# Combine weights of a mixture of experts: one SBUF row per expert, spread by a load, in place of a store to memory and loads from it

### Which function is being tuned?

```python
# x: 4 x 1024 x 128, after the attention; E = 8 experts, F = 256, K = 2
h = layernorm(x)
logits = einsum('th,eh->te', h, router_w)
topk_logits, topk_idx = top_k(logits, K)
probs = softmax(topk_logits)
combine = zeros((T, E)).at[arange(T)[:, None], topk_idx].add(probs)
hmid = gelu(einsum('th,efh->etf', h, w1) + b1[:, None, :])
y = einsum('etf,ehf->eth', hmid, w2) + b2[:, None, :]
x = x + einsum('eth,te->th', y, combine)
```

### Which lines change?

`combineT` becomes 8 rows of 512 (it was 32 rows of 128): four transposes, one for each tile of 128 tokens, write it, in place of one. The store to memory and `combine_dram` go. Each of the eight loads reads one row of `combineT`, in one SBUF partition, 128 times, and writes a copy to each partition of `combine_all`; all eight are issued one behind the other, with no wait between them.

Beside this the order of work is another. In the back half the transposes come ahead of expert 2's hidden products, the transposed attention product (`x1T_ps`, now in bank 4) moves behind expert 1, its sum into `acc` behind the first lower part, some weighings ahead of a lower part, and the banks of `h_ps` and the last `y_ps` are dealt out anew. In the front half (left out below) the start has 9 warming products for 7; the centred key weights are made ahead of the last four token transposes; the centred query and value weights, the router's and `q_ps` come earlier among the key products, with ScalarE's copies to match; and `x_boT` on GpSimd moves behind `x_hat`.

```diff
     AHEAD = 3
     COMBINE_AT = 2
     W_PARTS = 4
-    WARM = 7
+    WARM = 9
     WX = P + E
 
     with ExitStack() as ctx:
...
         gaps = sb("gaps", [P, OWN, E])
         tanh_gaps = sb("tanh_gaps", [P, OWN, E])
         combine = sb("combine", [P, E, OWN])
-        combineT = sb("combineT", [E * OWN, P])
+        combineT = sb("combineT", [E, HW])
 
 
         hidden_hi = sb("hidden_hi", [P, E, FC, HW], F32R)
...
         combine_all = sb("combine_all", [P, E, HW])
         weighted_y = sb("weighted_y", [P, E, HW])
         acc = sb("acc", [P, HW])
-        combine_dram = nc.dram_tensor("combine_dram", [E * OWN, P], F32, kind="Internal").ap()
 
         bank = [ctx.enter_context(nc.psum_tensor(f"bank{i}", [P, HW], F32)) for i in range(8)]
         center = center_router[:, 0:D]
...
         knT_ps, ksum_ps, kvT_ps = bank[1][:, 0:D], bank[0][:, 0:D], bank[6][:, 2 * P:2 * P + D]
         den_ps = [bank[4][:, 0:2 * P], bank[7][:, 0:2 * P]]
         w_x1_ps, w_x1T_ps = bank[1][:, D:D + WX], bank[1][:, 3 * P:3 * P + D]
-        x1_ps, x1T_ps = [bank[b][:, 0:WX] for b in (5, 0, 6, 3)], bank[2]
+        x1_ps, x1T_ps = [bank[b][:, 0:WX] for b in (5, 0, 6, 3)], bank[4]
         xn2T_ps = [bank[4][:, 0:2 * P], bank[7][:, 0:2 * P]]
         scratch = bank[7][:, 2 * P:4 * P].rearrange("p (n j e) -> p n j e", j=OWN, e=E)
         top8, at_least, above, gap1, key8, chosen = [scratch[:, n] for n in range(6)]
-        combT_ps = bank[7][0:E * OWN, 0:P]
-        h_ps = [[bank[1], bank[5]], [bank[0], bank[6]], [bank[3], bank[2]]]
+        combT_ps = bank[7][0:E, :]
+        h_ps = [[bank[1], bank[2]], [bank[5], bank[0]], [bank[6], bank[3]]]
         OUTPUTS = [(e, slice(0, HW)) for e in range(E - 1)]
         OUTPUTS += [(E - 1, slice(h * HW // 2, (h + 1) * HW // 2)) for h in range(2)]
-        y_ps = [bank[b] for b in (4, 7, 4, 7, 4, 7, 3, 2, 1)]
+        y_ps = [bank[b] for b in (4, 7, 4, 7, 4, 7, 6, 3, 1)]
 
         NAMES = """x_in wk_in w_attn_in small_in w1_in w2_in
             one_set filled row_set consts_set center_set ident_set masks_once masks_set
...
             sp.dma_start(w2_sb[:, :], w2T).then_inc(s["w2_in"], 16)
 
             sp.wait_ge(s["combT_done"], 1)
-            sp.dma_start(combine_dram, combineT[:, :]).then_inc(s["comb_stored"], 16)
-            sp.wait_ge(s["comb_stored"], 16)
             for e in range(E):
-                if e >= 2:
-                    sp.wait_ge(comb_in[e - 2], 16)
-                rows = combine_dram[e * OWN:(e + 1) * OWN, :].rearrange("(o j) p -> o (j p)", o=1)
-                sp.dma_start(combine_all[:, e, :], rows.broadcast_to([P, HW])).then_inc(comb_in[e], 16)
+                sp.dma_start(combine_all[:, e, :], combineT[e:e + 1, :].unsqueeze(1).broadcast_to([1, P, HW])).then_inc(comb_in[e], 16)
 
             for h, summed in enumerate(("halves_first", "halves_second")):
                 sp.wait_ge(s[summed], 1)
...
             dve.wait_ge(s["stats2_done"], 1)
             V.bn_aggr(moments2[:, 0, :], parts2[:, 0, :]).then_inc(s["moments2_done"], 1)
             scaled_queries(1)
+            dve.wait_ge(s["rstd2_done"], 1)
+            norm2(0)
             stats2(2)
             stats2(3)
             dve.wait_ge(s["stats2_done"], 3)
             V.bn_aggr(moments2[:, 2, :], parts2[:, 2, :])
             V.bn_aggr(moments2[:, 3, :], parts2[:, 3, :]).then_inc(s["moments2_done"], 1)
-            dve.wait_ge(s["rstd2_done"], 1)
-            norm2(0)
+            normed_lo(0)
+            dve.wait_ge(s["rstd2_done"], 2)
+            norm2(2)
             router_logits(0)
             dve.wait_ge(s["xn2_act"], 1)
             router_logits(1).then_inc(s["logits_done"], 1)
-            dve.wait_ge(s["rstd2_done"], 2)
-            norm2(2)
-            normed_lo(0)
             dve.wait_ge(s["xn2T_done"], 2)
             V.tensor_copy(xn2_hi[:, cols(2, 2)], xn2T_ps[1]).then_inc(s["xn2_hi_done"], 1)
             normed_lo(1)
...
             dve.wait_ge(s["tanh_done"], 1)
             V.scalar_tensor_tensor(combine[:, :, :].rearrange("p e j -> p j e"), tanh_gaps[:, :, :], 1.0, chosen,
                                    ALU.add, ALU.mult).then_inc(s["combine_done"], 1)
-            dve.wait_ge(s["x1T_done"], 1)
-            V.tensor_tensor(acc[:, :], x1T_ps[:, :], x_boT[:, :], ALU.add).then_inc(s["added"], 1)
 
             def hi(i, c):
                 dve.wait_ge(s["gelu_done"], i * FC + c + 1)
...
             dve.wait_ge(s["combT_ps_done"], 1)
             V.tensor_scalar(combineT[:, :], combT_ps, 0.5, None, ALU.mult).then_inc(s["combT_done"], 1)
             lo(0, 0)
+            dve.wait_ge(s["x1T_done"], 1)
+            V.tensor_tensor(acc[:, :], x1T_ps[:, :], x_boT[:, :], ALU.add).then_inc(s["added"], 1)
             lo(0, 1)
             lo(1, 0)
             lo(1, 1)
...
             weigh(0)
             lo(4, 0)
             hi(4, 1)
+            weigh(1)
             lo(4, 1)
-            weigh(1)
             lo(5, 0)
+            weigh(2)
             lo(5, 1)
-            weigh(2)
             lo(6, 0)
+            weigh(3)
             hi(6, 1)
             lo(6, 1)
-            weigh(3)
             lo(7, 0)
+            weigh(4)
             lo(7, 1)
-            for n in range(4, E):
+            for n in range(5, E):
                 weigh(n)
             add_half(0)
             weigh(E)
...
             pe.wait_ge(s["w_done"], 1)
             attention(0)
             attention(1)
-            pe.wait_ge(s["w_done"], 2)
-            T.matmul(x1T_ps[:, :], w_x1T[:, :], qsT[:, :], start=True, stop=True).then_inc(s["x1T_done"], 1)
-
             def normed_columns(h):
                 pe.wait_ge(s["xn2_dve"], h + 1)
                 pe.wait_ge(s["xn2_act"], h + 1)
...
             def output_products(n):
                 i, t = OUTPUTS[n]
                 dst = y_ps[n][:, t]
+                if n == 0:
+                    pe.wait_ge(s["added"], 1)
                 if n == 1:
                     pe.wait_ge(s["combT_done"], 1)
                 if 2 <= n < 6:
...
 
             half = [cols(0, 2), cols(2, 2)]
             normed_columns(0)
+            pe.wait_ge(s["w_done"], 2)
             pe.wait_ge(s["w1_lo_done"], 1)
             pe.wait_ge(s["xn2_hi_done"], 1)
-            from_upper(0, 0, half[0])
-            pe.wait_ge(s["logits_done"], 1)
-            from_upper(0, 1, half[0])
-            normed_columns(1)
+            for c in range(FC):
+                from_upper(0, c, half[0])
             pe.wait_ge(s["xn2_lo_done"], 1)
             for c in range(FC):
                 from_rest(0, c, half[0])
-            pe.wait_ge(s["logits_done"], 2)
+            normed_columns(1)
+            pe.wait_ge(s["logits_done"], 1)
             hidden_products(1, half[0])
             pe.wait_ge(s["xn2_lo_done"], 2)
             hidden_products(0, half[1])
             hidden_products(1, half[1])
+            T.matmul(x1T_ps[:, :], w_x1T[:, :], qsT[:, :], start=True, stop=True).then_inc(s["x1T_done"], 1)
+            pe.wait_ge(s["combine_done"], 1)
+            for j in range(OWN):
+                last = T.transpose(combT_ps[:, cols(j)], combine[:, :, j], ident[:, :])
+            last.then_inc(s["combT_ps_done"], 1)
             pe.wait_ge(s["w1_lo_done"], 2)
-            pe.wait_ge(s["added"], 1)
             hidden_products(2, cols(0, OWN))
-            pe.wait_ge(s["combine_done"], 1)
-            T.transpose(combT_ps, combine[:, :, :].rearrange("p e j -> p (e j)"), ident[:, :]).then_inc(s["combT_ps_done"], 1)
             for i in range(3, E):
                 if i % EXPERTS_PER_PART == 0:
                     pe.wait_ge(s["w1_lo_done"], i // EXPERTS_PER_PART + 1)
```

More of the change, by code:

```diff
@@ L164, in attention_moe_program @@
             xn2T_done xn2_hi_done xn2_lo_done logits_done
-            route gaps_done tanh_done combine_done combT_ps_done combT_done comb_stored
+            route gaps_done tanh_done combine_done combT_ps_done combT_done
             w1_lo_done w2_lo_done
@@ L244, in _ @@
                             pattern=[[DH, NH], [0, DH]], channel_multiplier=-1).then_inc(s["masks_set"], 1)
-            pool.wait_ge(s["xT_done"], 2)
-            pool.wait_ge(s["wk_in"], 16)
-            g.tensor_scalar(x_boT[:, :], xT_sb[:, 0:HW], wk_sb[:, D:D + 1], None, ALU.add).then_inc(s["x_boT_done"], 1)
             for h in range(2):
@@ L260, in _ @@
                         .then_inc(s["x_hat_done"], 1)
+            pool.wait_ge(s["xT_done"], 2)
+            pool.wait_ge(s["wk_in"], 16)
+            g.tensor_scalar(x_boT[:, :], xT_sb[:, 0:HW], wk_sb[:, D:D + 1], None, ALU.add).then_inc(s["x_boT_done"], 1)
             def lower_weights(whole, hi, lo, hi_done, lo_done, n):
@@ L307, in _ @@
             token_columns(1)
+            act.wait_ge(s["wkc_ps_done"], 1)
+            A.activation(wkc[:, :], wkc_ps, ACT.Copy).then_inc(s["wkc_done"], 1)
             def scales(h):
@@ L322, in _ @@
             scales(0)
-            act.wait_ge(s["wkc_ps_done"], 1)
```

(23 more changed lines are left out.)

### What did one profiled run look like?

How to read it: one execution, slowest core, us unless ns; L and a number is a source line. 1 busy time by engine, 2 the same in 40 slices (tenths; PEclk the granted TensorE clock), 3 DMA queues, 4 the chain that set the end, 5 groups by cost and what they waited for, 6 DMA issues and landing times.

```text
span 56.9 us, 786 instructions; the slowest of 8 cores (55.2 to 56.9 us)
## 1 busy us (share of the span) xinstructions
PE 43.4 (76%) x226; PEld 35.0 (61%) x226; DVE 34.4 (60%) x111; ACT 29.7 (52%) x64; POOL 31.0 (55%) x45
## 2 busy tenths in 40 slices
PE   3993778999979958584927489999999999991000
PEld 3992658967669835174906178778888888890000
DVE  3502973545153255759841499989998996870920
ACT  4400690366330696690499999993979394000000
POOL 2800299899999999999700000006276435588400
PEclk9999955799999999999999999999999999999985
DMA  0398699982000000000000000972817555000041
GB/s 0 78 341 208 148 303 322 294 305 86 0 0 17 0 0 0 0 0 0 0 6 0 0 12 10 131 228 102 238 62 248 88 184 187 9 0 0 0 142 43
DMA packets 2356, 5.39 MB, mean 95 GB/s; under 512 B 272, under 2 KB 944, under 8 KB 2096
## 3 DMA queue, kind: packets, MB, share of 16 engines
q1 hardware_dynamic: 2352, 5.34, 31.9%
HBM read 5.06 MB, written 0.28 MB: 94 GB/s over the span
## 4 chain that ended last, share of the span: by engine, by line
PE 48%; ACT 13%; DVE 12%; DMA 8%; POOL 6%; issue 4%; POOLq 1%; ACTq 1%; DVEq 0%
DMA x_sb<-x_tok 8%; PE bank L710 6%; ACT hidden_hi L385 6%; ACT bank L386 5%; PE bank L631 5%; PE bank L711 5%; POOL acc L289 5%; PE bank L714 4%; PE bank L638 3%; PE bank L740 3%; PE bank L737 3%; PE bank L736 3%; PE bank L625 3%; DVE weighted_y L554 2%; PE bank L662 2%
## 5 line engine op out<-in xcount | busy, mean ns | idle before, releaser
L289 POOL TENSOR_TENSOR acc<-acc,weighted_y 128x512 f32<-128x512 f32 x6 | 7.8, 1295 | 15.8 <-DVE weighted_y L554 15.7
L385 ACT ACTIVATE hidden_hi<-bank,smalls_sb 128x512 fp32r<-128x512 f32 x13 | 9.2, 708 | 4.6 <-PE bank L714 4.6
L547 DVE TENSOR_TENSOR hidden_lo<-bank,hidden_hi 128x512 fp32r<-128x512 f32 x16 | 10.4, 681 | 1.1 <-ACT bank L386 0.7
L386 ACT ACTIVATE bank<-bank,smalls_sb 128x512 f32<-128x512 f32 x16 | 10.6, 682 | 0.0
L264 POOL TENSOR_TENSOR w_lo<-w_sb,w_hi 128x512 fp32r<-128x512 f32 x8 | 10.2, 1270 | 0.6
L710 PE MATMUL bank<-xn_hi,w_hi 128*128 128x512 f32 (+1 forms) x20 | 7.3, 367 | 4.0 <-DVE acc L538 1.5
L710 PEld LDWEIGHTS bank<-xn_hi,w_hi 128*128 128x128 f32 x20 | 3.7, 187 | 5.5 <-issue 2.4
L711 PE MATMUL bank<-xn_hi,w_lo 128*128 128x512 f32 (+1 forms) x20 | 6.9, 350 | 0.0
L714 PE MATMUL bank<-xn_lo,w_hi 128*128 128x512 f32 (+1 forms) x20 | 6.9, 354 | 0.0
L737 PE MATMUL bank<-hidden_hi,w_lo 128*128 128x512 f32 (+1 forms) x18 | 6.5, 369 | 0.0
L736 PE MATMUL bank<-hidden_hi,w_hi 128*128 128x512 f32 (+1 forms) x18 | 6.5, 369 | 0.0
(11 more groups left out here) (117 smaller groups left out, 78.7 us busy)
## 6 DMA issues: line engine op xcount, KB each, us to landing
combine_all<-combine_dram SPq DMA_DIRECT2D x8, 256.0 KB, 3.4
w_sb<-w1T SPq DMA_DIRECT2D x1, 1024.0 KB, 8.8
w_sb<-w2T SPq DMA_DIRECT2D x1, 1024.0 KB, 10.8
x_sb<-x_tok SPq DMA_DIRECT2D x1, 512.0 KB, 4.6
out<-acc SPq DMA_DIRECT2D x2, 128.0 KB, 1.7
w_attn_sb<-w_attn SPq DMA_DIRECT2D x1, 192.0 KB, 4.2
smalls_sb<-smalls SPq DMA_DIRECT2D x1, 80.0 KB, 5.8
wk_sb<-wkT SPq DMA_DIRECT2D x1, 64.5 KB, 4.4
```

What stands on the lines that cost most here:

```text
L289: g.tensor_tensor(acc[:, :], acc[:, :], weighted_y[:, e, :], ALU.add).then_inc(s["added"], 1)
L385: A.activation(hidden_hi[:, i, c, :], h, ACT.Gelu, bias=bias).then_inc(s["hi_act"], 1)
L386: A.activation(h, h, ACT.Gelu, bias=bias).then_inc(s["gelu_done"], 1)
L547: V.tensor_tensor(hidden_lo[:, i, c, :], h_ps[i % 3][c][:, :], hidden_hi[:, i, c, :].bitcast(F32), ALU.subtract)\
```

### What were the times without the change?

| | before |
|---|---|
| time, median of 3 runs | 58.71 us (58.56 to 59.04) |
| time of the profiled execution | 58.65 us |
| its span, slowest core | 56.9 us (cores: 55.2 to 56.9) |
| busy: PE / PEld / DVE / ACT / POOL | 43.4 / 35.0 / 34.4 / 29.7 / 31.0 us |
| the chain that ended last | PE 48%, ACT 13%, DVE 12%, DMA 8%, POOL 6% |
| DMA traffic of a core | 5.39 MB in 2356 packets |

### What was expected?

The prediction took the eight loads, each out of one SBUF partition, as the bound: bytes from about 32 us, 78 us of loads, 4.3 us after, a span of 114.3, plus 1.8 us: 116 us, range 90 to 138 us.

### Did it help?

The kernel now needs 91.0% more time.

The changed kernel takes 112.44 us (112.41 to 112.88, 4 runs) against 58.88 us before, a ratio of 1.910, 95% interval 1.897 to 1.923.

The account below looks back on a forecast made before the run.

Parts of the forecast that it names:

- the loads would set the end: Back half: eight combine loads, each from one SBUF partition, served at no more than one engine's pace, engines queueing; slower 0.85.
- The pace: Combine loads out of one SBUF partition: at 26.9 GB/s a load takes 9.7 us; at 21.3 GB/s, eight take 98 us.
- Start and tail: Back half: combine weights at about 29.5 us, bytes flowing from about 32 us; after the loads 4.3 us to span's end.
- the bytes of all eight loads: Combine loads, 2.10 MB in all out of SBUF: 78 us at 26.9 GB/s.
- One partition: Source of each combine load: one partition served at no more than one engine's pace; skill's port of partitions 0 to 3: 27.6 GB/s.
- The way to a faster time: Back half: one partition feeds all engines like memory, loads stay hidden, PE waits mostly go, 56.7 us; faster 0.12.

### Why was the prediction right, and where it was off?

- **That the loads would set the end: right.** The main cause of the 112.44 us is that each of the eight loads reads its row in one SBUF partition, from which all 16 DMA engines together got 27.1 GB/s. The prediction took it that a row in one SBUF partition is handed out at no more than one DMA engine's pace, with 16 engines queueing. Most loads followed each other by 9.6 to 9.7 us, 27.1 GB/s, where it had put 9.7 us by an upper bound of 26.9 GB/s. The weighings waited 58.6 us in all for these loads. With the store to memory and the loads from it, two under way at a time, put back alone, the kernel took 56.24 us instead of 112.44, and with the eight loads still out of SBUF and still queued without a wait, but each reading its row from sixteen partitions that hold copies of it, 56.55 us.
- **The pace came so near by luck.** 26.9 GB/s was taken from one slice of the kernel before, 86 GB/s at a DMA share of 0.2 or more, taken as 0.2. The fullest slice, 341 GB/s, gave 21.3 GB/s an engine, and with that pace the sum would have been 136 us. An undisturbed 2 KB packet took 84 ns, 24.4 GB/s. So the 27.1 GB/s measured are a little more than one engine's pace: the limit is that of the partitions read, as below, and the two happen to lie near each other.
- **Start and tail: nearly right.** The bytes were to flow from 32 us, and the first packet started at 31.06 us. The combine weights stood at 28.4 us, not at the 29.5 of the sum, and the first load, issued at 29.85 us, took 1.2 us to its first packet. Behind the last packet came 4.6 us, predicted 4.3.
- **The term that was mis-sized: the bytes of all eight loads.** Put at 78 us, they took 75.0 us, from 31.06 to 106.06 us. With the start 0.9 us early and the tail 0.3 us long, that makes the difference between the span of 114.3 us in the sum and the 110.6 us measured. The step that failed is the one that took the loads for strictly one behind the other. As the fourth load ended and the fifth began, packets of 84 ns stood among those of 1,076 ns and the rate rose to 45 GB/s over a slice of 2.77 us; that is worth some 2 of the 3 us. The rest is the pace, 27.3 GB/s from 34 to 68 us where the sum had 26.9. The fourth load reads row 3 of `combineT` and the fifth row 4, which lie in different groups of four partitions. That queued loads run into each other where their groups differ shows in another pair of runs: with each load reading four neighbouring copies of its row, the kernel took 94.99 us, and 134.58 us once each load waited for the one before. Why the last load came after only 7.52 us is argued, not shown: engines that had got ahead may have begun it early.
- **One partition, or several that share a way out: the second.** The prediction spoke of one partition, and named a port that four share beside it. The runs settle it: with loads that keep 4 engines busy, a row read from copies in four neighbouring partitions came at 25 GB/s, and from four partitions that lie 4 apart at 98 to 110 GB/s in most slices; the kernel then took 59.97 us. By the Trainium skill ("SBUF — State Buffer", "Door 1: The DMA port swizzle") partitions 0 to 3 share a port and gave 27.6 GB/s; the 27.1 GB/s here agree. The estimate by it, 76 us for the eight loads, was nearer to the measured 75.0 us than the 78 was.
- **The way to a faster time: sized well, its condition false.** It held that if SBUF fed all engines as memory does, waits of 1.46 and 0.97 us on PE would mostly go and the time be 56.7 us. With the way over memory put back, PE kept one wait of 0.23 us there and the time was 56.24 us. The rest of the change, the new order of the work above all, is a real gain of some 5% (3.5 to 6%), and the changed loads hid it.

### What carries over to other kernels?

Ask of each DMA how many groups of SBUF partitions it reads at one time, not only how many bytes it moves: a row spread from one partition to all came at 27 GB/s, so 2.1 MB took 75 us. A row that must be spread can go over memory (3.5 us a load here, 56.24 us in all), or be written by the transpose into 16 partitions and read from there (56.55 us in one run). There the eviction stayed at 0.7 us and the store goes, but forming the weights 16 times took 0.69 us where it had taken 0.21. And look at the DMA share and the GB/s together: 9 tenths busy at 27 GB/s means that the engines mostly waited.

### What did the runs show that was not expected?

- One packet of 2 KB took 84 ns alone, 307 to 315 ns with four engines at one group of four partitions, and 1,076 ns with sixteen: the wait grows with the engines that share the group, so more engines bring next to nothing, 27 GB/s with sixteen against 25 with four.
- Reading fewer, well chosen partitions can leave engines out: with four copies of each row, four partitions apart, the loads held only about a quarter of the DMA share and moved 100 GB/s; with sixteen copies the kernel was 3.4 us faster (56.55 us in one run, for 59.97).
- Queued loads of different experts overlapped by themselves: with sixteen copies of each row up to 232 GB/s, against at most 96 GB/s with one load at a time (56.55 and 70.68 us).
